# Two attention stages computed by pairs of items, and six smaller moves beside them

## The diff under test

- **Pairs in shared and causal attention.** Scores of two items are issued together in four strips, the second pair behind the first half of the first item's transposes. The values of two items go into one block of 128 rows (16 rows of each 32 are item 0's, 16 are item 1's, by zero-padded values), with one block of spread inverses, one scaling and one output product a pair. The inverses are written widened (`DENX`).
- The number of `keep_busy` matmuls in a stage goes from 8 to 12, and they sit ahead of every half item's transposes.
- The transfer of the last experts goes behind that of `w12`.
- `rstd` on GpSimd is one operation and not two: epsilon comes in through a third triple in `BN`.
- The causal keys' products move: from ahead of the ternary and the shared turn, to around the latent turn (in place of two `keep_busy`) and around the wait for the ternary signs.
- `wo_2` and `wo_3` have half the size. The causal values are evacuated by four copies and not two.

```diff
-FIRST_TURN = {"shared": 4, "causal": 4}
+FILLERS = {"shared": (4, 1, 1, 1, 1, 1, 2, 1), "causal": (4, 1, 1, 1, 1, 1, 2, 1)}
@@ attention_fills
+    v = [[(7, (phase, "w", m)), (6, (phase, "v", m))] for m in range(2)]
+    order = s[0] + s[1] + t[0][:1] + s[2] + s[3] + t[0][1:] + t[1] + v[0] + t[2] + [(3, (phase, "y", 0)), v[1][1]]
+    return order + t[3] + v[1][:1]
@@ sync engine
-            for g in range(NG):
+            for g in range(NG - 1):
                 experts(g)
...
             sp.dma_start(w12[:, :, 0:H1], a["w12"]).then_inc(mlp_loaded, 16)
+            experts(NG - 1)
@@ gpsimd engine
             def rstd(n):
                 pool.wait_ge(mv_ready, n + 1)
-                link(pool.tensor_tensor(RS[:, :], MV[:, 1:2], eps[:, :], ALU.add))
-                pool.tensor_tensor(RS[:, :], RS[:, :], neg_half[:, :], ALU.pow).then_inc(rstd_ready, 1)
+                pool.tensor_tensor(RS[:, :], MV[:, 1:2], neg_half[:, :], ALU.pow).then_inc(rstd_ready, 1)
@@ vector engine
+            def wide_inverse(phase, n):
+                wait_drained(dve, phase, "s0", n)
+                wait_drained(dve, phase, "s1", n)
+                den = DEN[:, n, :].unsqueeze(2).to_broadcast([P, HG, HD])
+                dve.reciprocal(DENX[:, n // 2, :, n % 2, :], den).then_inc(inverse_ready, 1)
+            def rows_out(phase, m):
+                bank = wait_filled(dve, phase, "w", m)
+                dve.tensor_copy(RD[:, m * P:(m + 1) * P], PS[:, bank, 0:P]).then_inc(drained[bank], 1)
+            def pair_out(phase, m):
+                bank = wait_filled(dve, phase, "v", m)
+                wait_drained(dve, phase, "w", m)
+                dve.tensor_tensor(OV[:, m, :], PS[:, bank, 0:P], RD[:, m * P:(m + 1) * P], ALU.mult) \
+                    .then_inc(drained[bank], 1)
+            def pair_attention(phase):
+                raw_maxima(phase, 0)
+                raw_maxima(phase, 1)
+                turned_out(phase, 0, 0)
+                raw_maxima(phase, 2)
+                turned_out(phase, 0, 1)
+                raw_maxima(phase, 3)
+                wide_inverse(phase, 0)
+                turned_out(phase, 1, 0)
+                wide_inverse(phase, 1)
+                turned_out(phase, 1, 1)
+                rows_out(phase, 0)
+                turned_out(phase, 2, 0)
+                pair_out(phase, 0)
+                wide_inverse(phase, 2)
+                turned_out(phase, 2, 1)
+                turned_out(phase, 3, 0)
+                wide_inverse(phase, 3)
+                rows_out(phase, 1)
+                pair_out(phase, 1)
@@ tensor engine
+            def pair_scores(phase, m):
...
+                for i in range(2):
+                    for a in range(4):
+                        n, x, j = 2 * m + a // 2, a % 2, 2 * m + i
+                        rows = slice(PAD * a, PAD * (a + 1))
+                        keys = kT3[rows, j, :] if causal else keys_2[rows, :]
+                        last = mm(PS[:, FILLS[phase, f"s{x}", n][0], i * S:(i + 1) * S],
+                                  (q3 if causal else XTP)[rows, j, :], keys, start=not causal,
+                                  stop=not causal or i == 1, tile_position=(PAD * a, 0))
...
             def attention(phase):
+                pair_scores(phase, 0)
+                turned(phase, 0, (0,))
+                pair_scores(phase, 1)
+                turned(phase, 0, (1,))
                 turned(phase, 1)
+                pair_rows(phase, 0)
+                pair_values(phase, 0)
+                pair_values(phase, 1)
                 turned(phase, 2)
+                pair_output(phase, 0)
+                pair_values(phase, 2)
                 turned(phase, 3)
+                pair_rows(phase, 1)
+                pair_values(phase, 3)
+                pair_output(phase, 1)
...
+            causal_keys(0, 0)
             turn("latent")
-            keep_busy(2, 4)
+            causal_keys(0, 1)
...
-            causal_keys(0)
             turn("ternary")
+            causal_keys(1, 0)
             pe.wait_ge(signs_ready, 4)
...
             centred("wb", wb_2)
-            causal_keys(1)
+            causal_keys(1, 1)
```

More of the change, by code:

```diff
@@ L60, in attention_fills @@
     t = [[((6, 2, 4, 0)[n] + x, (phase, f"t{x}", n)) for x in range(2)] for n in range(ITEMS)]
-    v = [[(6 + n % 2, (phase, "v", n))] for n in range(ITEMS)]
-    more = []
     if phase == "latent":
+        v = [[(6 + n % 2, (phase, "v", n))] for n in range(ITEMS)]
         more = [(6, (phase, "q", 2)), (7, (phase, "q", 3))] + [(4 + n, ("fold", "out", n)) for n in range(1, 4)]
-    order = s[0] + s[1] + more + s[2] + t[0] + s[3] + t[1] + v[0] + t[2] + v[1]
-    return order + [(3, (phase, "y", 0))] + t[3] + v[2] + v[3]
+        order = s[0] + s[1] + more + s[2] + t[0] + s[3] + t[1] + v[0] + t[2] + v[1]
+        return order + [(3, (phase, "y", 0))] + t[3] + v[2] + v[3]
+    v = [[(7, (phase, "w", m)), (6, (phase, "v", m))] for m in range(2)]
+    order = s[0] + s[1] + t[0][:1] + s[2] + s[3] + t[0][1:] + t[1] + v[0] + t[2] + [(3, (phase, "y", 0)), v[1][1]]
+    return order + t[3] + v[1][:1]
 def all_fills():
@@ L85, in all_fills @@
             order += [(7, ("abs", 0))]
-    order += [(1, ("fold", "out", 0)), (5, ("abs", 1)), (7, ("latent", "turn", 0)), (6, ("latent", "q", 0)),
+    order += [(1, ("fold", "out", 0)), (5, ("abs", 1)), (4, ("k3", 0)), (7, ("latent", "turn", 0)), (6, ("latent", "q", 0)),
               (7, ("latent", "q", 1))]
     order += attention_fills("latent")
-    order += [(0, ("centred", "wq", 0)), (1, ("centred", "ra", 0)), (2, ("k3", 0)), (7, ("ternary", "turn", 0))]
+    order += [(0, ("centred", "wq", 0)), (1, ("centred", "ra", 0)), (7, ("ternary", "turn", 0)), (6, ("k3", 1))]
     order += [(k, ("ternary", "up", k)) for k in range(3)] + [(3, ("ternary", "y", 0))]
-    order += [(0, ("centred", "wb", 0)), (6, ("k3", 1)), (7, ("shared", "turn", 0))]
+    order += [(0, ("centred", "wb", 0)), (7, ("shared", "turn", 0))]
     order += attention_fills("shared")
@@ L145, in build @@
         X, gates = first[:, 0:D], first[:, D:]
[L146 to L147 removed]
+        BN, MV, RS = sb("BN", [P, 9]), sb("MV", [P, 2]), sb("RS", [P, 1])
+        neg_half = sb("neg_half", [P, 1])
         carrier = sb("carrier", [P, 4])
@@ L526, in causal_values_out, with heads @@
                 act.wait_ge(pool_consts, 1)
-                heads = lambda t: lambda ps: ps[:, t * D:(t + 1) * D].rearrange("p (h d) -> p h d", h=NH)
-                evacuate(("v3", 0), *[(V3[:, t, :, 0:HD], heads(t)) for t in range(2)])
+                def heads(t, b):
+                    dst = V3[:, t, :, :].rearrange("p (m b j) c -> p m b j c", m=2, b=2)
+                    src = lambda ps: ps[:, t * D:(t + 1) * D].rearrange("p (m b j d) -> p m b j d", m=2, b=2, j=HG)
+                    return dst[:, :, b, :, b * HD:(b + 1) * HD], lambda ps: src(ps)[:, :, b, :, :]
+                evacuate(("v3", 0), *[heads(t, b) for t in range(2) for b in range(2)])
             def exponents(phase, n):
@@ L584, in _ @@
             query_out(1)
+            causal_keys_out(0)
             attention("latent")
@@ L679, in add_bias @@
                 link(dve.scalar_tensor_tensor(X[:, :], bias, gate, X[:, :], ALU.mult, ALU.add))
-            for dst, value in ((ones[:, :], 1.0), (SC[:, :], LOW), (LG[:, :], LOW), (absum[:, :], 0.0)):
+            for dst, value in ((ones[:, :], 1.0), (SC[:, :], LOW), (LG[:, :], LOW), (absum[:, :], 0.0),
+                               (BN[:, 6:8], 0.0), (BN[:, 8:9], D * 1e-5)):
                 last = dve.memset(dst, value)
@@ L821, in values_out @@
                 bank = wait_filled(dve, phase, "v", n)
-                w = 2 * P if phase == "latent" else P
+                w = 2 * P
                 link(dve.tensor_copy(RD[:, 0:w], PS[:, bank, w:2 * w]))
-                dst = OT[:, n % 2, :] if phase == "latent" else OV[:, n, :]
-                dve.tensor_tensor(dst, PS[:, bank, 0:w], RD[:, 0:w], ALU.mult).then_inc(drained[bank], 1)
+                dve.tensor_tensor(OT[:, n % 2, :], PS[:, bank, 0:w], RD[:, 0:w], ALU.mult).then_inc(drained[bank], 1)
@@ L828, in attention @@
             def attention(phase):
-                latent = phase == "latent"
+                if phase != "latent":
+                    return pair_attention(phase)
+                latent = True
                 def maximum(n):
[L832 to L835, removed]
+                    maxima(n, halves=2 if n == 0 else 1)
                 maximum(0)
@@ L849, in attention @@
                 turned_out(phase, 1, 0)
-                if not latent:
-                    turned_out(phase, 1, 1)
                 values_out(phase, 0)
@@ L1200, in _, with causal_keys @@
             weight_means(1, 2, 3)
[L1202 to L1209, removed]
+            def causal_keys(k, c):
+                if c == 0:
+                    pe.wait_ge(kv3_loaded, 32)
+                    begin("k3", k)
+                bank, _ = FILLS["k3", k]
```

(174 more changed lines are left out.)

29 lines of the change are left out of this document (11 added, 18 removed).

## What the kernel has to compute

```python
x = x + tanh(g_xattn[0]) * graph_attention(ctx, LN(x))         # top-k of a 256x256 similarity
x = x + tanh(g_ffn[0])   * mixture_of_experts(LN(x))           # 16 experts and a shared one
x = x + tanh(g_xattn[1]) * latent_attention(LN(x), ctx)        # 16 heads, "latent"
x = x + tanh(g_ffn[1])   * ternary_mlp(LN(x))                  # weights to -1, 0, 1 by mean |w|
x = x + tanh(g_xattn[2]) * shared_attention(LN(x), ctx)        # 16 heads of 16, 4 key groups
x = x + tanh(g_ffn[2])   * lora_experts(LN(x))                 # "lora"
x = x + tanh(g_xattn[3]) * causal_attention(LN(x), ctx)        # 16 heads of 16, causal mask
x = x + tanh(g_ffn[3])   * adapter_experts(LN(x))              # "adapter"
# shared and causal attention, per head:
#   probs = softmax(q k^T / 4); out = probs v; y = concat(out) Wout
# ternary: gamma = mean(|w|); w = clip(round(w / (gamma + 1e-8)), -1, 1)
```

## Where the time went without the edit

| | before |
|---|---|
| device time, median of 2 runs | 166.13 us (165.64 to 166.62) |
| the profiled execution's own time | 165.04 us |
| its span, slowest core (core 7) | 162.9 us; all cores 161.3 to 162.9 |
| busy, core 7: TensorE / VectorE / ScalarE / GpSimd | 150.4 / 94.2 / 64.3 / 14.0 us |
| transfers | 23.24 MB, nearly all in the first half |
| mean granted TensorE clock of the cores | 0.987 to 1.0 |

### Its profile

One profiled execution on the slowest core, in us unless ns is written; L12 is line 12 of the kernel. 1 busy time (PEld: TensorE's weight loads), 2 busy tenths in 40 slices (PEclk: granted clock), 3 DMA queues, 4 the chain that ended last, 5 costly groups with the idle time before them and its releaser, 6 DMA issues.

```text
span 162.9 us, 3290 instructions; the slowest of 8 cores (161.3 to 162.9 us)
## 1 busy us (share of the span) xinstructions
PE 150.4 (92%) x1262; PEld 119.7 (73%) x1262; DVE 94.2 (58%) x263; ACT 64.3 (39%) x184; POOL 14.0 (9%) x43
## 2 busy tenths in 40 slices
PE   7987999999999949899999998999999999899993
PEld 6654558899999939587577677987787768678671
DVE  0699972525335327658599744234996551889461
ACT  3355575121101264229793012203981032596120
POOL 2420015000000000300000010010000101210010
PEclk9999999999999987999999999999999999999999
DMA  5899999999999999994000000000000000000000
GB/s 88 261 293 308 318 341 339 350 339 350 333 326 325 305 270 398 296 273 129 4 0 0 0 6 0 0 0 4 0 0 4 0 0 0 6 0 0 4 2 32
DMA packets 6383, 23.24 MB, mean 143 GB/s; under 512 B 712, under 2 KB 2464, under 8 KB 5600
## 3 DMA queue, kind: packets, MB, share of 16 engines
q1 hardware_dynamic: 6368, 23.03, 44.6%
HBM read 22.90 MB, written 0.13 MB: 141 GB/s over the span
## 4 chain that ended last, share of the span: by engine, by line
PE 49%; DMA 28%; DVE 12%; issue 4%; ACT 2%; SPq 2%; POOL 1%; DVEq 0%; POOLq 0%
DMA arena<-in_w 21%; DMA arena<-in_mix 7%; PE PS L1229 5%; PE PS L1085 5%; PE PS L1372 3%; PE PS L1250 3%; PE PS L1265 3%; PE PS L1309 2%; PE PS L1298 2%; PE PS L1283 2%; PE PS L1159 2%; DVE arena L749 2%; PE PS L1245 2%; PE PS L1035 2%; PE PS L1172 2%
## 5 line engine op out<-in xcount | busy, mean ns | idle before, releaser
L1159 PE MATMUL PS<-XT,WE 128*128 128x128 f32 x200 | 25.3, 287 | 0.5 <-DMA WE<-in_experts 0.4
L1159 PEld LDWEIGHTS PS<-XT,WE 128*128 128x128 f32 x200 | 24.8, 203 | 1.0 <-DMA WE<-in_experts 0.6
L1085 PE MATMUL PS<-ones 128*128 128x128 f32 x114 | 19.7, 303 | 1.1 <-DVE absum L682 1.1
L1085 PEld LDWEIGHTS PS<-ones 128*128 128x128 f32 x114 | 16.2, 205 | 4.8 <-issue 3.5
L542 ACT ACTIVATE WE<-PS,NM,RS 128x256 f32<-128x256 f32 x32 | 17.6, 577 | 5.0 <-DVE NM L801 2.7
L1229 PE MATMUL PS<-tables,WE 128*128 128x128 f32 x96 | 13.2, 277 | 1.0 <-ACT WE L542 0.6
L807 DVE TENSOR_REDUCE NM<-PS 128x2 f32<-128x512 f32 x16 | 9.9, 683 | 6.7 <-PE PS L1250 6.7
L507 ACT ACTIVATE early<-PS 128x512 f32<-128x512 f32 (+2 forms) x7 | 3.9, 552 | 22.9 <-PE PS L1159 22.9
L817 DVE COPY WE<-PS 128x512 f32<-128x512 f32 x20 | 12.7, 670 | 0.3 <-PE PS L1229 0.3
L1229 PEld LDWEIGHTS PS<-tables,WE 128*128 128x128 f32 x96 | 10.6, 141 | 3.0 <-ACT WE L542 1.2
L771 DVE SCALAR_TENSOR_TENSOR gated<-early,PS 128x512 f32<-128x512 f32 (+2 forms) x7 | 4.4, 630 | 14.1 <-ACT early L507 9.7
(11 more groups left out here) (209 smaller groups left out, 256.6 us busy)
## 6 DMA issues: line engine op xcount, KB each, us to landing
WE<-in_experts SPq DMA_DIRECT2D x5, 1536.0 KB, 29.4
arena<-in_out SPq DMA_DIRECT2D x4, 640.0 KB, 17.7
arena<-in_mix SPq DMA_DIRECT2D x4, 576.0 KB, 10.0
arena<-in_wq SPq DMA_DIRECT2D x4, 512.0 KB, 13.3
arena<-in_w SPq DMA_DIRECT2D x1, 1408.0 KB, 34.1
WE<-in_experts SPq DMA_DIRECT2D x1, 1152.0 KB, 17.4
WE<-in_experts SPq DMA_DIRECT2D x1, 768.0 KB, 37.3
arena<-in_w3T SPq DMA_DIRECT2D x1, 640.0 KB, 34.3
```

The source lines that it names most:

```text
L1085: mm(PS[:, bank, 0:P], ones[:, :], ones[:, :], start=True, stop=True)
L1159: last = mm(PS[:, bank, f * P:(f + 1) * P], w[:, c, f * P:(f + 1) * P], XT[:, c, :], start=c == 0, stop=c == 1)
```

## Forecast, written ahead of the run

The prediction took VectorE to become the limit of the shared and causal attention stages once pairs shortened TensorE's program. Gains of 3.6 + 0.5 + 0.27 + 0.4 - 0.1 = 4.7 us gave 161.4 us, range 159.2 to 163.4.

## Measured

Change in run time: +2.6%.

The changed kernel takes 170.75 us (median of 11 runs, 169.91 to 174.14), against 166.2 us for the kernel before (10 runs). The ratio is 1.0262, with a 95% interval of 1.022 to 1.0304: slower by 2.6%, where 161.4 us was forecast. The slowest of the eleven, 174.14 us, is left out of the ratio, as slow executions are left out of every ratio here. The profiled execution took 171.22 us. Its span, core 5's, is 169.3 us, and the eight cores lie between 166.2 and 169.3 us; before they lay between 161.3 and 162.9 us.

What follows compares the result with a forecast made beforehand.

Steps and rivals of the forecast that it cites:

- VectorE as the limit of a stage: Shared and causal attention: pairs shorten TensorE's program more than VectorE's, so VectorE, needing 11.3 us, becomes the limit.
- The gap that I did name: Attention stages: the second pair of scores waits for the first item's exponentials, leaving VectorE idle 0.6 to 1.3 us.
- Four inverses for 0.7 us: Attention stages, VectorE: four inverses take 0.7 us, an estimate, within its 11.3 us.
- the other terms of the 11.3 us: VectorE, per attention stage: 8 maxima 4.95 us, 7 copies 4.45 us, about 1.2 us left of halved scaling products and copies.
- 13.5 to 14.2 us for a stage, 3.6 us less for two: Attention stages: 13.5 to 14.2 us against 16.3 causal; with shared an easier 15.3, 3.6 us less in all.
- Its terms (1.1, 11.3, 0.6 to 1.3 and 0.4 us): Per attention stage: VectorE's start after first scores 1.1 us, work 11.3, idle 0.6 to 1.3, last output product 0.4.
- The pairs save 1.8 us a stage: Shared and causal attention: pairing items makes each stage some 1.8 us shorter.
- The other moves gain 1.1 us: Outside the pairs: earlier w12 0.5 us, one GpSimd operation less 0.27, shared norm 0.4, latent-turn key products minus 0.1.
- the earlier `w12`: Removes a wait of 2.12 us on core 7 but 0.24 on core 1; worth about 0.5 us, not 2.
- The other two terms: Shared norm: GpSimd operation and moved key products gain about 0.4 us together; key products around the latent turn cost 0.1.
- One GpSimd operation less, 0.27 us: Ternary norm: one GpSimd operation less gains 0.27 us with its hand-over.
- The stated way to end slower: Attention: late second score burst stops maxima, exponentials and transposes overlapping; each stage grows 2 us, 169 us; slower by over 2%: 0.03.

## Looking back

### Why the prediction was wrong

The cause of the slowdown is the order of TensorE's program in the two attention stages. Ready transposes stand behind blocks that wait for VectorE, so each engine waits for the other. With those transposes moved ahead and nothing else, the kernel took 162.49 us where the changed one took 170.75 us (0.986 and 1.026 of the kernel before, each timed beside it). With the attention stages put back to items and all other moves kept it took 161.47 us (0.980).

Where the two stages' 9.8 us went on the slowest core, by the lengths of the stages in the traces (shared + causal, against 15.3 + 16.3 us before). They are read from four traces: the kernel before, the changed kernel (core 5, its slowest, and core 3, which kept the full clock), and the changed kernel with the transposes of items 2 and 3 moved ahead, or of item 2 alone:

| what | us | from |
|---|---|---|
| item 3's transposes behind the values of item 2 | 1.8 + 1.8 | 15.6, 16.4 to 17.4, 18.2 |
| item 2's transposes behind the first pair's inverse rows | 1.4 + 1.4 | 17.4, 18.2 to 18.9, 19.7 |
| TensorE at the lower clock after the wait, core 5 | 1.2 + 1.8 | 18.9, 19.7 to 20.0, 21.4 |
| what the pairs cost with the transposes first | 0.3 + 0.1 | 15.3, 16.3 to 15.6, 16.4 |

Point by point:

- **VectorE as the limit of a stage, with 11.3 us of work and 0.6 to 1.3 us of idle time: the step that failed.** The work is 12.2 us. Between its first maximum and its last product VectorE stood idle for 4.8 us at full clock (18.9 us of stage, less 1.2 us before the first maximum, less 12.2, less 0.7 behind the last product, where I had put 0.4). I had added up VectorE's work and allowed one gap, for the second pair of scores, and had not set the TensorE program out step by step against what each of its waits needs. The gap that I did name was there, and no more than I had put it at: with the scores put back to items a stage was 0.9 us shorter. The two that I did not name were worth 3.2 us a stage: moving the transposes of item 2 ahead gave 1.4 us, those of item 3 another 1.8 us.
- **Four inverses for 0.7 us: mis-sized.** I took the price of a 128x4 inverse, 0.17 us, for one that had become 128x64. It took 0.54 us. With narrow inverses (which leave out the second item's sums) a stage was 1.0 us shorter at full clock, and VectorE's work was 10.75 us, so the other terms of the 11.3 us had been some 0.5 us too large.
- **13.5 to 14.2 us for a stage, 3.6 us less for two: the sum was slightly off.** Its terms (1.1, 11.3, 0.6 to 1.3 and 0.4 us) give 13.4 to 14.1 us, and the middle of the stated 13.5 to 14.2 us taken from 16.3 and 15.3 us gives 3.9 us. These slips are small beside the error above.
- **The pairs save 1.8 us a stage: not even with the best order tried.** With the transposes ahead, TensorE's work falls from 15.1 to 13.1 us in the shared stage, but VectorE's rises from 11.6 to 12.1 us, since four wider inverses cost more (4 x 0.37 us) than two scalings and two copies fewer give (4 x 0.29 us), and the stage is 15.6 us against 15.3. TensorE was relieved as forecast, but the stage came out 0.3 us above its old length and not 1.8 us below. What limits it there was not tested, and neither was this order together with narrow inverses.
- **The clock was left out.** Ahead of the first pair's inverse rows TensorE stood idle for 2.4 us in either stage. On five of eight cores in the shared stage and three in the causal stage of the profiled execution its granted clock then fell to 1.2 GHz. Core 5 had both, core 3 neither, and they differ by 1.2 and 1.8 us. With ten matmuls in the wait no core fell in the stages and the slowest span was 166.5 and not 169.3 us; its time, 1.029 (1.020 to 1.037) of the kernel before, can't be told from the changed kernel's 1.026, so no timed median shows what the clock costs. The Trainium skill, TensorE: Matmul & The Clock Gate, Part 1: The HAM clock gate, says that the throttled clock is the default and that activity lifts it. The filled wait agrees, with a granted clock of 1.00 in both stages on all eight cores.
- **The other moves gain 1.1 us: too little.** With them alone the kernel was 3.4 us faster (2.4 to 4.4). Two terms were put too small. For the earlier `w12` I took core 1, which had begun its mixture late in that one execution (its router product came at 30.09 us, 26.6 to 28.5 us on the others), for a bound. In the kernel without pairs the product for the second weight mean, which follows the last experts, came at 65.3 us on the slowest core, and at 67.3 us before: 2.0 us where I had put 0.5. Part of this is clock: before, three cores had fallen to 1.2 GHz after idle stretches of 1.9 to 2.1 us there, and none does now. The second of them is the causal keys' product, moved from ahead of the ternary turn. I gave it nothing there, since the chain of waits led through the signs on VectorE. It gained about 0.8 us: from the last latent output product to the first ternary product it takes 4.64 us now and took 5.65, and some 0.25 us of that is the GpSimd operation of the next point. The other two terms were small and stayed so: from the first ternary product to the first shared scores it took 12.2 us and takes 12.0 without pairs, where I had put a gain of 0.4 us, and the key products around the latent turn, put at a cost of 0.1 us, cost nothing that can be seen (from the second weight mean to the last latent output product 26.9 us before and 26.8 without pairs).

The gain at the ternary turn shows in the chain of waits around the ternary layer's start, before the change:

```profile
94.23 1.15 PE PS L1295 x4
...
98.57 1.03 DVE arena L749
99.60 0.28 issue
99.88 0.68 PE PS L1372 x4
```

and after it, on core 5:

```profile
91.67 1.13 PE PS L1357 x4
92.80 2.57 PE PS L1051 x16
95.37 0.31 PE PS L1014 x2
95.69 0.63 PE PS L1245 x2
96.31 5.55 PE PS L1458 x48
```

The signs that end at 99.60 before are those of `w3`, which the product at 99.88 does not need. TensorE needed the turned input. The normalised rows were ready at 98.00 us, but their transpose (98.92) stood behind the keys' product, begun at 97.86, and the turned input was copied out by 99.77:

```profile
98.92 0.44 PE L977 MATMUL PS<-tables,XN 128*128 128x128 f32 x2
99.39 0.38 ACT L413 ACTIVATE XT<-PS 128x256 f32<-128x256 f32 x1 [1.14 <-PE PS L977]
```

After the change the transpose came 0.06 us after the rows. The wait had two candidates that ended close together, and the chain named the wrong one.

- **One GpSimd operation less, 0.27 us: held in size.** The step from the variance to the inverse root is one operation of 0.56 us, where it had been 0.20, a hand-over of 0.07 and 0.58 us.
- **The stated way to end slower** was that maxima, exponentials and transposes no longer overlap, at 2 us a stage. Overlap was lost, but the reason given (late scores) accounts for 0.9 us a stage, and blocks in TensorE's order for 3.2. The 169 us named there is close to the 170.75 us measured by luck, and the chance of 3% was far too small.

### What to carry to other kernels

Where one engine's program is reordered, set it out against the events that each wait needs, and ask of every block behind a wait whether it was ready before; a sum of busy times can't show two engines taking turns. Put work that is ready (here transposes whose exponentials were done) ahead of work that waits for the other engine, and join two items only if nothing then waits for the later one's input ahead of ready work. When a change makes an operand wider, price it by its new shape.

### What the runs showed of the hardware

- The 128x64 inverse on VectorE took 0.54 us and the 128x4 one 0.17 us: about 6 ns for each further column ((0.54 - 0.17) / 60). Copies of 128x512 and 128x128 took 0.67 and 0.29 us, about 1 ns a column. The Trainium skill, VectorE: DVE Perf Modes, section Walkthrough: the 8-slice pipeline in each mode, describes the reciprocal as an iterated divide with a repeat count of 8. The dearer column fits that; no run here shows the repeats themselves.
- An idle stretch of 2.4 us on TensorE, the same on all eight cores, was followed by the lower clock on some cores and not on others of the same execution. Before the change it followed idle stretches of 1.94, 1.94 and 2.12 us ahead of the last experts on three cores, and did not follow 1.88 us on a fourth. So a wait that looks the same in every core cost some of them 1.2 to 1.8 us more a stage, and the slowest core sets the time.
- Scores in four 32-row strips at once took 1.15 us for two items, and the four items' scores 2.3 us in two bursts; in strips of two, three items had taken 2.00 and the fourth 1.13 us. So 3.13 us of scores became 2.30 us. A likely reason that it was not more is that items 0 and 1 already lay in different strips and followed each other; no run here tests that.
